# A convolution stage with decoding in four 32-column tiles and the encoded tokens kept in DRAM

**Trace summary.** The page is one execution under the profiler, slowest core; times in us unless marked ns, Lnnn a source line. Parts: engine busy times, 40 slices in busy tenths (PEclk is TensorE's granted clock), DMA queues, the critical chain, the costliest instruction groups (busy, mean ns, idle before and its releaser), DMA issues. The chain is left out here.

```text
span 4935.1 us, 114471 instructions
## 1 busy us (share of the span) xinstructions
PE 3973.6 (81%) x47102; PEld 2011.1 (41%) x47102; DVE 2561.7 (52%) x3415; ACT 1820.9 (37%) x3298; POOL 118.6 (2%) x185
## 2 busy tenths in 40 slices
PE   1499999999999999999994555579999998655554
PEld 0244344444444444444431254456665664223232
DVE  6355555555555555555532742258888885411111
ACT  0234444434444444444432500034554454333332
POOL 0000000000000000000001200000000000000000
PEclk9699999999999999999997755579999999855555
DMA  6332222323322322223203300000000000000000
GB/s 120 87 76 65 67 67 63 82 66 70 70 68 65 80 65 67 67 62 83 66 20 67 79 3 5 5 11 9 9 9 13 9 9 5 0 2 15 17 17 17
DMA packets 99362, 218.70 MB, mean 44 GB/s; under 512 B 42939, under 2 KB 51267, under 8 KB 98979
## 3 DMA queue, kind: packets, MB, share of 16 engines
q1 hardware_dynamic: 92003, 193.60, 17.5%
q0 software_dynamic: 6976, 19.29, 1.5%
HBM read 49.09 MB, written 25.37 MB: 15 GB/s over the span
## 5 line engine op out<-in xcount | busy, mean ns | idle before, releaser
L449 PE MATMUL ps<-conv_hi,cw_glu_hi 128*128 128x512 f16 x2048 | 781.4, 382 | 5.2 <-DVE conv_lo L665 5.2
L450 PE MATMUL ps<-conv_lo,cw_glu_hi 128*128 128x512 f16 x2048 | 777.7, 380 | 0.0
L451 PE MATMUL ps<-conv_hi,cw_glu_lo 128*128 128x512 f16 x2048 | 777.7, 380 | 0.0
L1683 PE MATMUL ps<-rn_yx,fw_vw 128*32 128x32 f32 x4096 | 331.4, 252 | 315.7 <-ACT rn_yx L1694 313.5
L675 DVE SCALAR_TENSOR_TENSOR conv_th<-ps,cw_bglu,conv_th 128x512 f32<-128x512 f32 x256 | 192.3, 751 | 482.7 <-PE ps L451 481.6
L1683 PEld LDWEIGHTS ps<-rn_yx,fw_vw 128*32 128x32 f32 x4096 | 193.5, 141 | 453.6 <-ACT rn_yx L1694 451.3
L449 PEld LDWEIGHTS ps<-conv_hi,cw_glu_hi 128*128 128x128 f16 x2048 | 199.9, 98 | 429.3 <-issue 151.8
L538 ACT ACTIVATE conv_th<-ps,cw_bglu 128x512 f32<-128x512 f32 x256 | 175.7, 686 | 526.2 <-PE ps L451 526.2
L1694 ACT ACTIVATE rn_yx<-ps 64x32 f32<-64x32 f32 x1024 | 195.6, 191 | 426.2 <-PE ps L1683 426.0
L434 PE MATMUL ps<-conv_zb,cw_toep 64*32 64x64 f32 x8192 | 287.2, 219 | 53.2 <-DMA conv_za<-conv_zt 47.6
L434 PEld LDWEIGHTS ps<-conv_zb,cw_toep 64*32 64x32 f32 x8192 | 245.7, 107 | 162.6 <-issue 162.6
(11 more groups left out here) (332 smaller groups left out, 6398.1 us busy)
## 6 DMA issues: line engine op xcount, KB each, us to landing
conv_zb<-conv_zt SPq DMA_DIRECT2D x256, 132.0 KB, 2.4
conv_za<-conv_zt SPq DMA_DIRECT2D x256, 132.0 KB, 2.4
conv_zb<-conv_zt SPq DMA_DIRECT2D x256, 131.9 KB, 2.4
conv_za<-conv_zt SPq DMA_DIRECT2D x256, 131.9 KB, 2.4
prep_xall<-in_x_dram SPq DMA_DIRECT2D x8, 1024.0 KB, 29.9
conv_xin<-in_x_dram SPq DMA_DIRECT2D x32, 256.0 KB, 3.4
conv_xo<-in_x_dram POOLq DMA_DIRECT2D x64, 128.0 KB, 2.6
conv_tokens<-conv_xo POOLq DMA_DIRECT2D x64, 128.0 KB, 2.4
```

The lines of the kernel that those rows point to most:

```text
L449: pe.matmul(o, w.glu_hi[:, k, col], t.hi[:, par, k, tok], start=(k == 0), stop=False)
L450: pe.matmul(o, w.glu_hi[:, k, col], t.lo[:, par, k, tok], start=False, stop=False)
L451: mm = pe.matmul(o, w.glu_lo[:, k, col], t.hi[:, par, k, tok], start=False, stop=(k == CH - 1))
L1683: mm = pe.matmul(ps[k:k + Q, n % 8, 0:B], f.vw[:, k:k + Q], t.yx[:, n, :], start=True, stop=True)
```

**Old kernel.**

| What | Value |
|---|---|
| median of the runs before | 4945.15 us |
| the profiled execution | 4936.58 us, its span 4935.1 us |
| PE, DVE, ACT busy over the span | 81%, 52%, 37% |
| 400 to 2600 us (inside the convolution): PE, DVE, ACT busy | 2173.43, 1180.47, 926.63 of 2200.00 us |
| the same stretch: granted TensorE clock, DMA share, DMA rate | 1.00, 0.29, 67 GB/s |
| f16 matmuls of 128x512 in a row | start 0.22 us apart (1004 to 1030 us) |
| PE idle before L419, waiting for ACT's L520 | 24.8 us in 28 waits |
| items in that stretch | 236 (decoding matmuls x472, two records each) |

**Task.**

```python
h = jnp.einsum('bdl,de->ble', u, W_enc) + b_enc
z = jnp.swapaxes(h, 1, 2)
y = jnp.fft.irfft(jnp.fft.rfft(z, n=n_fft) * jnp.fft.rfft(K, n=n_fft), n=n_fft)[..., :L]
y = y + D[:, None] * z
y = jax.nn.gelu(jnp.swapaxes(y, 1, 2))
g = y @ W_glu + b_glu
g = g[..., :D_MODEL] * jax.nn.sigmoid(g[..., D_MODEL:])
h = _layernorm(h + g, ln_gamma, ln_beta)
out = h @ W_dec + b_dec
```

**Modification.**

- Decoding: the 64-column tile becomes two tiles of 32 columns, so that there are four tiles of 32 columns.
- `again`, its PSUM bank and its bias are gone. Each half of a channel block of encoded tokens (`zs`, 128 x 1024 in f32, 0.52 MB) is stored to DRAM by SyncE ahead of its windows (`keep`); ScalarE's queue loads a 128x512 tile (0.26 MB) one item ahead (`fetch`), and `gated_sum` adds it in SBUF. The sum is now unscaled, so two scale factors fall away.
- The freed bank gives the first encoding two banks in turn.
- `u` has one buffer in place of two; both input loads and both normalisations come late in the group.

```diff
-    G, TP, EP, RP, D = bank[0:4], bank[4], bank[5], bank[6], bank[7]
+    G, TP, EP, D = bank[0:4], bank[4], bank[5:7], bank[7]
...
+                def keep(G0, par, c, b):
+                    hold(sp, s.sp_passed, s.e_sb, NP * G0 + NT * c + 2 * b + 2)
+                    if c == 0 and b == 0 and (not isinstance(G0, int) or G0 >= 2):
+                        hold(sp, s.sp_passed, s.s_ready, NP * (G0 - 1))
+                    at = slice(L * b, L * b + L)
+                    sp.dma_start(z_d[par, c, :, at], t.zs[:, at]).then_inc(stash[b], 16)
+
+                def body(g, par, more):
+                    for c in range(CH):
+                        for b in range(GB):
+                            keep(g + 1, 1 - par, c, b)
+                            windows(g + 1, c, b)
                     if more:
                         load(g + 2, 0)
...
-                    after(pe, s.e_sb, NP * G0 + k)
-                    rhs = t.u[:, par, BK * n:BK * n + BK]
+                    after(pe, s.e_sb, NP * G0 + k - 1)
+                    rhs = t.u[:, BK * n:BK * n + BK]
...
-                def again(g, par, n):
-                    j, m = n // CH, n % CH
-                    after(pe, s.s_ready, NP * g + n)
-                    rhs = t.u[:, par, BK * j:BK * j + BK]
-                    pe.matmul(RP, w.enc_hi[:, P * m:P * m + P], rhs, start=True, stop=False)
-                    pe.matmul(RP, w.enc_lo[:, P * m:P * m + P], rhs, start=False, stop=True).then_inc(s.r_ps, 1)
-
...
-                    pe.matmul(D[0:C, :], w.wc[:, m, 0:C], t.sv[:, n % 2, :], **f)
-                    pe.matmul(D[C:C + Q, :], w.wc[:, m, C:C + Q], t.sv[:, n % 2, :], **f)
+                    for o in (0, Q, C):
+                        pe.matmul(D[o:o + Q, :], w.wc[:, m, o:o + Q], t.sv[:, n % 2, :], **f)
                     pe.matmul(D[C + Q:P, :], w.wc[:, m, C + Q:P], t.sq[:, n % 2, :], **f).then_inc(s.dec_ps, 1)
...
                         if this:
-                            again(g, par, n)
...
+                        after(act, stash[n // 2], 16 * (CH * G0 + c))
...
+                def fetch(g, par, n):
+                    j, m = n // CH, n % CH
+                    act.wait_ge(stash[j // 2], 16 * (CH * g + m + 1))
+                    act.dma_start(t.zr[:, n % 2, :], z_d[par, m, :, BK * j:BK * j + BK]).then_inc(zr_in[n % 2], 16)
+
...
+                        if this and n < NP - 1:
+                            fetch(g, par, n + 1)
+                        elif nxt:
+                            if n == NP - 1:
+                                fetch(g + 1, 1 - par, 0)
...
-                    dve.wait_ge(s.r_ps, NP * g + n + 1)
+                    dve.wait_ge(zr_in[n % 2], 16 * (NP // 2 * g + n // 2 + 1))
                     after(dve, s.dec_ps, NP * g + n - 1)
-                    dve.scalar_tensor_tensor(out=t.sv[:, n % 2, :], in0=RP, scalar=w.bencs[:, m:m + 1], in1=th,
-                                             op0=ALU.add, op1=ALU.add).then_inc(s.s_ready, 1)
+                    dve.tensor_tensor(t.sv[:, n % 2, :], th, t.zr[:, n % 2, :], ALU.add).then_inc(s.s_ready, 1)
...
+    z_d = nc.dram_tensor("encoded", (2, CH, P, GT), F32, kind="Internal").ap()
```

More of the change, by code:

```diff
@@ L333, in _ @@
                 dve.tensor_scalar(w.bglu[:, 0:CH], w.bglu[:, 0:CH], SC, None, ALU.mult)
-                dve.tensor_scalar(w.bencs[:, :], w.benc[:, :], SC, None, ALU.mult)
                 dve.tensor_scalar(w.bglu[:, CH:2 * CH], w.bglu[:, CH:2 * CH], 0.5, None, ALU.mult)
@@ L346, in _, with conv @@
                 link(dve.tensor_tensor(w.bdec[0:C, :], bank[3][0:C, 0:1], t.bdec0[0:C, :], ALU.add))
-def conv(nc, i, w, bank, t_d):
-    G, TP, EP, RP, D = bank[0:4], bank[4], bank[5], bank[6], bank[7]
+def conv(nc, i, w, bank, t_d, z_d):
+    G, TP, EP, D = bank[0:4], bank[4], bank[5:7], bank[7]
     NP = CH * NT
@@ L356, in conv @@
         t = alloc(nc, ctx, "conv", dict(
-            xin=([C, L], F32), xo=([C, 2, BK], F32), u=([P, 2, GT], F16), zs=([P, GT], F32), zt=([P, GB, Q, K1], F32),
+            xin=([C, L], F32), xo=([C, 2, BK], F32), u=([P, GT], F16), zs=([P, GT], F32), zt=([P, GB, Q, K1], F32),
             za=([P, GB, Q, K1], F32), zb=([P, GB, Q, K1], F32), zo=([P, Q, NBLK], F32), y=([P, GT], F32),
             hi=([P, 2, CH, GT], F16), lo=([P, 2, CH, GT], F16), th=([P, 2, BK], F32), sv=([P, 2, BK], F32),
-            sq=([P, 2, BK], F32), dv=([P, L], F32), rm=([P, L], F32)))
+            sq=([P, 2, BK], F32), zr=([P, 2, BK], F32), dv=([P, L], F32), rm=([P, L], F32)))
         dec, v, rs, msq = t.dv[0:C, :], t.dv[C + Q:P, :], t.rm[0:C, :], t.rm[C + Q:P, 0:BK]
         s = sems(nc, ctx, "conv", "x_in xo_in0 xo_in1 nrm u_ready e_ps e_sb blank tr win00 win01 win02 win03 win10 win11 win12 win13 tp_ps gelu_done y_ready hi_ready "
-                          "lo_ready gate_ps glu_ps r_ps th_ready gs s_ready sq_ready dec_ps msq_ready v_ready ln rs_ready mul t_ready t_out passed sp_passed pool_passed")
-        xo_in = [s.xo_in0, s.xo_in1]
+                          "lo_ready gate_ps glu_ps stash0 stash1 zr_in0 zr_in1 th_ready gs s_ready sq_ready dec_ps msq_ready v_ready ln rs_ready mul t_ready t_out passed sp_passed pool_passed")
+        xo_in, stash, zr_in = [s.xo_in0, s.xo_in1], [s.stash0, s.stash1], [s.zr_in0, s.zr_in1]
         win = [[s.win00, s.win01, s.win02, s.win03], [s.win10, s.win11, s.win12, s.win13]]
@@ L389, in windows @@
                             sp.dma_start(flat(dst, there)[:, 1:], flat(t.zt, here)[:, :-1]).then_inc(win[b][c], 16)
-                def body(g, more):
+                def keep(G0, par, c, b):
[9 more added lines that the diff above has]
+                            windows(g + 1, c, b)
                     if more:
                         load(g + 2, 0)
[L394 to L397, removed]
                         load(g + 2, 1)
@@ L401, in _ @@
                 load(0, 1)
-                body(-1, True)
-                body(0, True)
+                body(-1, 1, True)
+                body(0, 0, True)
                 with sp.Fori(1, GN // 2 - 1) as it:
                     for e in range(2):
-                        body(it * 2 + (e - 1), True)
-                body(GN - 3, True)
-                body(GN - 2, False)
+                        body(it * 2 + (e - 1), 1 - e, True)
+                body(GN - 3, 1, True)
+                body(GN - 2, 0, False)
             @block.tensor
@@ L415, in encode @@
                         after(pe, s.u_ready, GB * G0 + n // 2 + 1)
-                    after(pe, s.e_sb, NP * G0 + k)
-                    rhs = t.u[:, par, BK * n:BK * n + BK]
+                    after(pe, s.e_sb, NP * G0 + k - 1)
+                    rhs = t.u[:, BK * n:BK * n + BK]
                     c = k // NT
-                    pe.matmul(EP, w.enc_hi[:, P * c:P * c + P], rhs, start=True, stop=False)
-                    pe.matmul(EP, w.enc_lo[:, P * c:P * c + P], rhs, start=False, stop=True).then_inc(s.e_ps, 1)
+                    pe.matmul(EP[n % 2], w.enc_hi[:, P * c:P * c + P], rhs, start=True, stop=False)
+                    pe.matmul(EP[n % 2], w.enc_lo[:, P * c:P * c + P], rhs, start=False, stop=True).then_inc(s.e_ps, 1)
                 def toeplitz(G0, k):
@@ L519, in z_out @@
                         after(act, s.tr, 8 * G0 + 2 * (c - 1) + n // 2 + 1)
-                    act.activation(t.zs[:, BK * n:BK * n + BK], EP, ACT.Identity, scale=1.0 / SC, bias=w.benc[:, c:c + 1]).then_inc(s.e_sb, 1)
+                        after(act, stash[n // 2], 16 * (CH * G0 + c))
+                    act.activation(t.zs[:, BK * n:BK * n + BK], EP[n % 2], ACT.Identity, scale=1.0 / SC, bias=w.benc[:, c:c + 1]).then_inc(s.e_sb, 1)
                 def gelu(G0, k):
@@ L550, in mean_square @@
                     at = BK * (j % 2)
-                    act.activation(dec[:, at:at + BK], D[0:C, :], ACT.Copy, scale=1.0 / SC)
+                    act.activation(dec[:, at:at + BK], D[0:C, :], ACT.Copy)
                     act.activation(msq, D[C:C + Q, :], ACT.Square).then_inc(s.msq_ready, 1)
@@ L557, in deviation @@
                     after(act, s.mul, GB * g + e)
-                    act.activation(v, v, ACT.Ln, scale=1.0 / (SC * SC), bias=w.lneps[C + Q:P, :]).then_inc(s.ln, 1)
+                    act.activation(v, v, ACT.Ln, bias=w.lneps[C + Q:P, :]).then_inc(s.ln, 1)
                     act.wait_ge(s.ln, GB * g + e + 1)
@@ L636, in normalize @@
                     dve.wait_ge(s.x_in, 16 * (GB * G0 + e + 1))
[L637 to L640, removed]
+                    after(dve, s.e_ps, NP * G0 - 2 * (1 - e))
                     x, tok = t.xin[:, :], slice(L * e, L * e + L)
@@ L644, in normalize @@
                     link(dve.tensor_scalar(x, x, sc, sh, ALU.mult, ALU.add))
-                    link(dve.tensor_scalar(t.u[0:C, par, tok], x, YSC, None, ALU.mult))
-                    dve.scalar_tensor_tensor(out=t.u[C:P, par, tok], in0=x, scalar=YSC, in1=t.u[0:C, par, tok],
```

(15 more changed lines are left out.)

**Estimate beforehand.** Copies of windows, not TensorE alone (4550 us), were taken to bound most of each group. Gains of 3.8 us over 15 groups (57 us) plus 23 us in the last made 80 us: 4865 us, range 4785 to 4935.

**Outcome.** Change in run time: +0.74%.

The changed kernel takes 4981.73 us (median of four runs, 4978.27 to 4986.23) against 4944.69 us: the ratio is 1.0074 (95% interval 1.0056 to 1.0091), slower by 37 us, and the interval leaves out 1. Its profiled execution took 4980.84 us, its span 4979.3 us. I had forecast 4865 us with a range from 4785 to 4935, so the direction was wrong and the time lies outside the range.

What follows compares the result with a forecast made beforehand.

Steps and rivals of the forecast that it cites:

- Decoding falls to 1.0 us if four tiles of 32 columns overlap: TensorE's decoding, per item: about 1.98 us falls to about 1.0 us if four 32-column tiles overlap as two do.
- Most of TensorE's saving is not collected: Convolution stage: TensorE alone would allow 4550 us, but issuing and landing sixteen window copies takes 13.3 us between Toeplitz blocks.
- The second bank of the first encoding removes 28 waits: First encoding on TensorE: a second bank removes 28 waits of about 1.1 us, 30 us more.
- The store and the loads lengthen the chain to 16 us: Window copies: a 0.52 MB store and two 0.26 MB loads make the chain 16 us, 2.7 longer.
- The stretch from the Toeplitz blocks to the next copies loses about 1.5 us: From first Toeplitz matmul to next copies, 1060.56 to 1076.79: about 1.5 us shorter; three such cycles give back 3.6 us.
- The first channel block gains about 3 us: First channel block of a group: about 3 us gained, beside 4.4 us for items 13 to 15 and 0.
- The sum by group: Gains and losses over one two-image group: 3.8 us gained, over 15 groups 57 us.
- the last, which has no copies: Last group of the kernel: without copies of windows it gains the full 23 us.
- The way to the other side that I named: Decoding: four tiles overlap only in pairs, keeping 2 us while copies are delayed; about 5000 us; slower had chance 0.10.

**Why the prediction was wrong.**

Two words first. A chain is the time from the first of the sixteen copies of a channel block to the first Toeplitz matmul that needs them; a stretch is the time from there to the next channel block's first copy. A group of two images has four of each, and the first stretch (41.6 us) is longer than the three others.

The main cause of the outcome is the traffic of the encoded tokens by DRAM. The changed kernel took 4981.73 us (ratio 1.0074); the same kernel with neither stores nor loads of the tokens (zeros added in their place) took 4701.56 us (0.9520): the traffic costs 274 us. Of it, 157 us go with the loads alone taken out (4821.87 us). The new decoding alone, on the kernel before, took 4789.12 us (0.9702), 147 us faster. So the change is a good half and a worse half: with the path by DRAM under the old decoding the kernel took 5064.05 us (1.0254).

The traffic costs in two ways, and the group shows their shares. With it the four chains take 62.5 us, without it 50.7: 11.8 us a group, about 177 us of the kernel, in which TensorE waits. The four stretches take 92.0 us with it and 85.4 without: 6.6 us a group, about 99 us. This second part is the slower clock behind the waits: sixteen needless matmuls in front of each wait, with all the traffic kept, brought the clock between 460 and 1900 us from 0.93 to 0.99 and the stretches to 85.3 us.

Point by point:

- Decoding falls to 1.0 us if four tiles of 32 columns overlap: right. In the changed kernel the four start within 0.02 us of each other and the next work starts 1.00 us later; it was 1.98 us. In the trace before, the two passes of the 64-column tile ran by themselves (1018.20 to 1019.20 us), and then the two 32-column tiles together (1019.20 to 1020.18 us). By the Trainium skill, TensorEngine Tiling (Array Packing), Key Properties, different tiles can run in parallel, but a change of the tiling mode drains the engine; both traces agree with that.
- Most of TensorE's saving is not collected, since the copies of windows pace the kernel: right. Sixteen copies take 10 us or more to issue and then have to land, and they can't start before the previous Toeplitz blocks are done. With the decoding alone, the chain stayed at 12.6 to 13.0 us, and 147 of 256 us arrived.
- The second bank of the first encoding removes 28 waits: right, they are gone. I had put them at about 1.1 us each; the trace before has 24.8 us in 28 waits, 0.9 each. The forecast did not use this term.
- The store and the loads lengthen the chain to 16 us: right in size, for the three later channel blocks. It was 15.1 to 15.6 us in the mean, against 12.8 to 13.2 before. With the store of the second half issued behind the copies, each chain lost 0.9 us (4895.12 us, 80 us better than the changed kernel); without the loads chains were 13.7 to 13.9 us.
- The stretch from the Toeplitz blocks to the next copies loses about 1.5 us: this is the step that failed. It was 16.2 us before and 16.5 to 17.1 us after. The work in it did shrink, but I had taken the wait of 5 us in front of it as only a wait. After it TensorE ran at half clock for some microseconds: the same f16 matmuls started 0.43 us apart in place of 0.22, for 3.1 us in the chain that was looked at, which is 1.5 us lost. It was so behind each of the 37 waits between 460 and 1900 us, and the mean granted clock from 400 to 2600 us fell from 1.00 to 0.93. Sixteen needless matmuls in front of each wait left the chains as long, brought these stretches to 14.8 to 15.1 us and the kernel to 4886.66 us, 93 us faster (0.9886). The Trainium skill, TensorE: Matmul & The Clock Gate, in "HAM oscillation — how this bites in real kernels", describes this pattern: work, a wait for DMA that lets the clock fall, and a slow start of the next piece, each time. The trace agrees.
- The first channel block gains about 3 us: also wrong. I had let its chain off from the contention. It grew from 14.1 to 16.2 us, while the stretch in front of it shrank from 48.7 to 41.6: together 5.0 us gained, where I had put 7.4.

The sum by group: I had 3.8 us gained, measured were 3.8 us lost (150.6 to 154.4). Of the 7.6 us between, the three later stretches are 6.2 (4.5 us to be gained, 1.7 lost) and the first chain with its stretch 2.4; the three later chains were 7.1 us longer where I had 8.1, 1 us the other way. Fifteen groups lose 57 us, and the last, which has no copies, was put at 23 us gained: 34 us slower by this sum, 37 measured. The way to the other side that I named (the four tiles overlap only in pairs, 5000 us) came near the time, but its mechanism did not happen.

The length of the wait and the clock go together in these kernels. Between 460 and 1900 us the waits for copies were 5.1 us in the mean in the changed kernel, with a clock of 0.93; 1.9 us with the added matmuls, at 0.99; and 1.4 us with the new decoding alone, at 1.00.

What stays open: why the loads and the store lengthen the chain by just these amounts was not traced. The second encoding bank, the single buffer of `u` and the late input loads were not tried each by itself; together with the second encoding gone they are worth 90 us (4701.56 against 4789.12 us, 0.9520 against 0.9702).

**What to carry to other kernels.**

A saving on the busiest engine counts only where no other chain closes the same loop. Look for a place where the engine's work and a chain of transfers are equally long (here 13.2 us each): there a further cut of the work is not collected, and what makes the transfers longer makes the loop longer. A wait newly made on TensorE is to be priced twice, once as idle time and once as the slower clock behind it. Splitting an uneven set of column tiles into even ones cost nothing here and is worth trying by itself. A value that one engine can compute again in 0.43 us is a poor candidate for transfer engines that are already busy: here they were 89% busy from 1048 to 1055 us, inside a burst of copies, and the second encodings cost TensorE at most 110 us (256 x 0.43) where the traffic cost 274.

**What the runs showed that was not expected.**

- The changed kernel got 93 us faster by sixteen useless matmuls before each of its waits for copies.
- The loads moved 0.52 MB at 12.6% of 14 us, 0.295 MB/us at full occupation, more than the 0.225 MB/us that the burst of copies alone gave; over 1065 to 1070 us all transfers together moved 284 GB/s at a share of 1.00. A rate taken from one kind of transfer did not hold for another. Why they differ was not looked into. The 0.52 MB store in the middle of the burst cost 0.9 us of chain, where I had expected 1.7 to 2.3 us from moving it.
- Taking the old decoding back cost 89 us in the changed kernel (1.0254 - 1.0074), where the new decoding gained 147 us on the kernel before: what it saves beside a chain that TensorE already waits for is not collected.
